# The first attention of a two-layer kernel: block-diagonal queries and values in place of masked spreading

**Profiler page.** One profiled execution on the slowest core, in us unless ns is written; L12 is line 12 of the kernel. 1 busy time (PEld: TensorE's weight loads), 2 busy tenths in 40 slices (PEclk: granted clock), 3 DMA queues, 4 the chain that ended last, 5 costly groups with the idle time before them and its releaser, 6 DMA issues.

```text
span 177.8 us, 3601 instructions; the slowest of 8 cores (171.9 to 177.8 us)
## 1 busy us (share of the span) xinstructions
PE 142.1 (80%) x1176; PEld 92.9 (52%) x1176; DVE 87.9 (49%) x192; ACT 88.4 (50%) x174; POOL 39.3 (22%) x64
## 2 busy tenths in 40 slices
PE   5754899997930999988698078999985889999980
PEld 1532888755920363654462033434333379899970
DVE  1639624436359848754287346677413244222143
ACT  0084428964458446431544129778860276533533
POOL 4063310799602007400501202221100000000000
PEclk9978579999985599999999659999999799999999
DMA  3910000000516999200021630000000000000001
GB/s 125 223 57 0 4 2 0 2 0 4 58 13 67 293 300 420 120 2 0 0 83 56 161 111 29 0 4 0 4 0 0 0 2 4 2 0 4 0 0 30
DMA packets 12346, 9.67 MB, mean 54 GB/s; under 512 B 8689, under 2 KB 11001, under 8 KB 11817
## 3 DMA queue, kind: packets, MB, share of 16 engines
q1 hardware_dynamic: 12185, 9.32, 18.8%
q10 hardware_dynamic: 144, 0.13, 0.2%
HBM read 8.46 MB, written 0.98 MB: 53 GB/s over the span
## 4 chain that ended last, share of the span: by engine, by line
PE 56%; DMA 13%; DVE 10%; ACT 8%; issue 7%; SPq 3%; ACTq 1%; DVEq 0%
PE ps L822 8%; PE ps L803 7%; PE ps L476 6%; PE ps L675 5%; PE ps L687 5%; PE ps L650 3%; PE ps L522 3%; DMA Qs<-q_scratch 3%; PE ps L542 3%; PE ps L518 3%; DMA v_scratch<-vb 3%; DMA Vblk<-v_scratch 2%; DMA wqkvT_sb<-wqkvT 2%; PE ps L538 2%; DMA k_scratch<-U 2%
## 5 line engine op out<-in xcount | busy, mean ns | idle before, releaser
L476 PE MATMUL ps<-idle 128*128 128x512 bf16 x92 | 26.5, 446 | 9.2 <-DMA Vblk<-v_scratch 7.3
L1319 DVE TENSOR_REDUCE neg_max<-ps 128x2 f32<-128x1024 f32 x16 | 19.2, 1222 | 10.2 <-PE ps L650 10.2
L1022 ACT ACTIVATE probs<-ps 128x512 f32<-128x512 f32 x32 | 18.4, 596 | 9.9 <-PE ps L675 9.2
L476 PEld LDWEIGHTS ps<-idle 128*128 128x128 bf16 x92 | 9.8, 110 | 22.2 <-issue 16.0
L1042 ACT ACTIVATE Z<-ps,late_sb 128x256 f32<-128x256 f32 x32 | 13.1, 475 | 10.4 <-PE ps L803 10.3
L822 PE MATMUL ps<-w_sb,Z 128*128 128x128 f32 x128 | 15.6, 276 | 0.5 <-ACT Z L1042 0.5
L822 PEld LDWEIGHTS ps<-w_sb,Z 128*128 128x128 f32 x128 | 15.2, 192 | 1.3 <-issue 0.9
L803 PE MATMUL ps<-M,w_sb 128*128 128x256 f32 x64 | 15.1, 381 | 0.0
L650 PE MATMUL ps<-states,Qs 128*128 128x512 bf16 x32 | 10.3, 410 | 5.3 <-DMA Qs<-q_scratch 4.6
L675 PE MATMUL ps<-Qs,states 128*128 128x256 bf16 x64 | 12.5, 287 | 1.1 <-ACT Qs L1011 0.7
L1413 DVE SCALAR_TENSOR_TENSOR sq<-ps,weight,sq 128x128 f32<-128x128 f32 x16 | 5.5, 350 | 15.5 <-PE ps L822 15.3
(11 more groups left out here) (211 smaller groups left out, 237.9 us busy)
## 6 DMA issues: line engine op xcount, KB each, us to landing
w_sb<-w SPq DMA_DIRECT2D x4, 1024.0 KB, 12.7
Z<-row_of SPq DMA_DIRECT2D x1, 864.0 KB, 16.2
states<-k_scratch SPq DMA_DIRECT2D x3, 288.0 KB
Qs<-q_scratch SPq DMA_DIRECT2D x3, 144.0 KB
k_scratch<-U SPq DMA_DIRECT2D x3, 128.0 KB
xT_sb<-xT SPq DMA_DIRECT2D x1, 256.0 KB, 3.9
x<-x_rows SPq DMA_DIRECT2D x1, 256.0 KB, 5.8
v_scratch<-vb SPq DMA_DIRECT2D x1, 256.0 KB, 5.0
```

Source lines behind the costliest of these rows:

```text
L476: nc.tensor.matmul(ps[:, bank, :], idle[:, 0:P], idle[:], start=True, stop=True)
L1022: nc.scalar.activation(probs[:, g % 2, k, j:j + 2, :].rearrange("p j t -> p (j t)"), ps[:, TILE_BANKS[k % 2], :], ACT.Exp).then_inc(s_prob ...
L1319: nc.vector.tensor_reduce(neg_max[:, p % 2, j * NQ:(j + 1) * NQ], ps[:, 2 * (u % 2):2 * (u % 2) + 2, :], AX, ALU.max, negate=True).then_in ...
```

**Timings so far.**

| what | value |
| --- | --- |
| time, median of 3 runs | 181.15 us (180.24 to 181.63) |
| time of the profiled execution | 179.35 us |
| its span, slowest core | 177.8 us (all cores 171.9 to 177.8) |
| busy: PE, DVE, ACT, POOL | 142.1, 87.9, 88.4, 39.3 us |
| chain that ended last: PE, DMA, DVE, ACT, issue | 56%, 13%, 10%, 8%, 7% |
| first step of the rotations ends on VectorE | 25.55 + 0.69 us |
| scores begin on TensorE | 42.98 us |
| the values are in the block layout, first weighted products | 57.65 us, 63.36 us |
| last weighted products begin | 71.23 us |
| result of the first attention copied from PSUM | 79.40 us |
| first scores of the second attention after its loads | 103.21 us |

**Computes.**

```python
x = L0_attn_query                                   # (4, 512, 128)
x = layernorm(x + attn(x));  x = layernorm(x + ffn(x))
# attn: 8 heads of 16, attention over the heads of one token (i, j), 4 circuits
qkv = query @ W_qkv.T + b_qkv
qq, kq, vq = (normed * exp(1j * phases) for q, k, v)
q_ent, k_ent = entangle(qq), entangle(kq)           # 3 rounds over the heads
coh = jnp.exp(1j * jnp.angle(jnp.sum(vq, axis=2, keepdims=True)))
for c in range(CIRCUITS):
    pattern = jnp.einsum('bsid,bsjd->bsij', jnp.conj(qa), ka)
    scores = jnp.abs(mod) ** 2 * SCALING
    probs = jax.nn.softmax(scores, axis=-1)
    w = jnp.sqrt(probs + 1e-12) * jnp.cos(coh_phase)
    co = jnp.einsum('bsij,bsjd->bsid', w.astype(jnp.complex64), vq) * coh
    amp = jnp.clip(jnp.abs(co), ERR_MIN, 1.0)
    final += sup_w[c] * amp * jnp.exp(1j * jnp.mod(jnp.angle(co), TWO_PI))
return jnp.real(final).reshape(B, S, E) @ W_out.T + b_out
# ffn: pre-norm attention (16 heads of 8, softmax over 512 tokens), then an
# 8-expert top-2 mixture with hidden size 512, each with a residual
```

**Modification.** Block-diagonal queries and values, one product per token for the scores, circuits summed by a product.

The queries of a token are laid out block-diagonal over the four quarters (`Qblk`), copied there head by head at the end of the rotations by ScalarE (two quarters) and VectorE (two), and one product over all 128 partitions gives a token index of all quarters its 32 rows by 16 columns of wanted scores, 128 products in all. The squares are one unmasked instruction per half and their sum one addition. The weights are not spread: they are transposed as they are (one instruction per half), and GpSimd instead writes the values block-diagonal over four token columns (`Vblk` from `Vc`) before they are needed. There are 128 weighted products of 32 by 32 by 64 in place of 32 of 128 by 64 by 128. The four circuits are summed by 32 products with a constant matrix (`fold`). The normalising and signs of the values move ahead of the first step of the rotations on ScalarE, VectorE and in the order of GpSimd, so their trip through DRAM and the weight loads behind it start earlier. The factor by the phase is multiplied into `woutT`. Dummy products are cut: 16 to 10, 14 to 4 and 25 to 4.

```diff
...
-        Vblk = sb("Vblk", [P, GROUPS, NT * QD])
-        (sqm,) = within(Z[1], (GROUPS, QH, T4, 2))
...
-        amp, mag, sgn = within(probs, (GROUPS, HC), (SLOTS, HC), (SLOTS, HC))
+        Vblk = sb("Vblk", [P, NT, ROWS_Y, COLS_X, QD])
+        Qblk = sb("Qblk", [P, QH, NT, P])
...
+        mag, sgn, ampT, Vc, sqs = within(probs, (TILES, ROWS_Y, COLS_X, QD), (TILES, ROWS_Y, COLS_X, QD),
+                                         (ROWS_Y, CIRCUITS, QH, NT), (NT, ROWS_Y, QD), (2, ROWS_Y * COLS_X // 2, 2, QH))
...
-        WARM = (7, 0, 16, 14, 3, 2, 7, 0, 6, 12, 0, 25)
+        WARM = (7, 0, 10, 4, 3, 2, 7, 0, 6, 12, 0, 4)
...
-            sp.wait_ge(s_clear_v, 1)
             for q in range(NT):
-                sp.dma_start(Vblk[BLK * q:BLK * (q + 1), :, QD * q:QD * (q + 1)],
-                             v_scratch[q].rearrange("j (t g) d -> (j t) g d", t=T4)).then_inc(s_v, 16)
+                sp.dma_start(Vc[:, q].rearrange("p y d -> p (y d)"),
+                             v_scratch[q].rearrange("j (a y) d -> a j (y d)", y=ROWS_Y)).then_inc(s_v, 16)
             n = N_EXP // 2
...
-            sp.wait_ge(s_expin, 2)
+            sp.wait_ge(s_state, STEPS)
...
-            nc.gpsimd.memset(Vblk[:], 0.0).then_inc(s_clear_v, 1)
+            nc.gpsimd.memset(Qblk[:], 0.0).then_inc(s_clear_q, 1)
...
-            pool.wait_ge(s_top, 1)
-            nc.gpsimd.tensor_scalar(U3[:, 0:2, QH - 1, :], U[1][:, :, QH - 1, :], 1.0, None, ALU.mult).then_inc(s_top_last, 1)
             pool.wait_ge(s_vinv, 1)
             vh = vb[:].rearrange("p t (h d) -> p (t h) d", d=QD)
             nc.gpsimd.tensor_tensor(vh, vh, vn[:].unsqueeze(2).to_broadcast([P, NT * QH, QD]), ALU.mult).then_inc(s_vn, 1)
+            pool.wait_ge(s_top, 1)
+            nc.gpsimd.tensor_scalar(U3[:, 1, QH - 1, :], U[1][:, 1, QH - 1, :], 1.0, None, ALU.mult).then_inc(s_top_last, 1)
+            pool.wait_ge(s_clear_q, 1)
+            pool.wait_ge(s_top_last, 1)
+            for q in range(NT):
+                r = slice(BLK * q, BLK * (q + 1))
+                nc.gpsimd.tensor_scalar(Qblk[r, QH - 1, q, :], U[1][r, 0, QH - 1, :], 1.0, None, ALU.mult).then_inc(s_top_block, 1)
+                pool.wait_ge(s_top_block, q + 1)
...
+            nc.gpsimd.tensor_scalar(woutT[:], woutT[:], trig[:, A_PHASE2:A_PHASE2 + 1], None, ALU.mult).then_inc(s_wout, 1)
             pool.wait_ge(d_ident, 16)
             nc.gpsimd.tensor_scalar(ident_b[:], ident[:], 1.0, None, ALU.mult).then_inc(s_identb, 1)
-            spread = amp[:].rearrange("p g (c j t) -> p g (c j) t", t=T4, c=CIRCUITS)
-            for k, g in enumerate(HALF_G):
-                pool.wait_ge(s_root, k + 1)
-                e2 = ex[:, g].rearrange("p g c j -> p g (c j)")
-                for t in range(1 + ACT_COLUMNS[k], T4):
-                    ins = nc.gpsimd.tensor_tensor(spread[:, g, :, t], e2,
-                                                  tmask[:, t:t + 1].unsqueeze(2).to_broadcast([P, GROUPS // 2, BLK]), ALU.mult)
-                ins.then_inc(s_spread_last, 1)
-            pool.wait_ge(s_sgn, N_AV // 2)
-            pool.wait_ge(s_weights, 1)
-            s4 = sgn[:, 0:HALF_SLOTS, :].rearrange("p g (c n) -> p g c n", c=CIRCUITS)
-            then(nc.gpsimd.tensor_tensor(s4, s4, sup_cos[:].unsqueeze(1).unsqueeze(3).to_broadcast([P, HALF_SLOTS, CIRCUITS, BLK]),
-                                         ALU.mult))
-            nc.gpsimd.tensor_tensor(s4[:, :, 0, :], s4[:, :, 0, :], s4[:, :, 1, :], ALU.add)
-            then(nc.gpsimd.tensor_tensor(s4[:, :, 2, :], s4[:, :, 2, :], s4[:, :, 3, :], ALU.add))
-            nc.gpsimd.tensor_tensor(meas[:, 0].rearrange("p i t g -> p g (i t)"), s4[:, :, 0, :], s4[:, :, 2, :],
-                                    ALU.add).then_inc(s_meas_first, 1)
+            pool.wait_ge(s_v, NT * 16)
+            for x in range(COLS_X):
+                ins = nc.gpsimd.tensor_scalar(Vblk[:, :, :, x].rearrange("p q y d -> p (q y) d"),
+                                              Vc[:].rearrange("p q y d -> p (q y) d"), xmask[:, x:x + 1], None, ALU.mult)
+            ins.then_inc(s_vspread, 1)
...
-            sv = ps[:, 0:4, :].rearrange("p k (g n) -> p (k g) n", n=2 * BLK)
             pe.wait_ge(s_swapped, N_CHUNK - 1)
             pe.wait_ge(s_swapped_dve, 1)
-            for half in HALF_G:
-                for g in range(half.start, half.stop):
+            pe.wait_ge(s_blocks, N_CHUNK)
+            pe.wait_ge(s_blocks_dve, N_CHUNK)
+            pe.wait_ge(s_top_block, NT)
+            def scores(h):
+                for at, (y, x) in enumerate(product(range(ROWS_Y)[HALVES[h]], range(COLS_X))):
+                    for tile in range(TILES):
+                        n = tile * BLK + x * ROWS_Y + y
+                        mm = nc.tensor.matmul(ps[BLK * tile:BLK * (tile + 1), SCORE_BANKS[h], at * 2 * QH:(at + 1) * 2 * QH],
+                                              Qblk[:, :, :, n].rearrange("p i q -> p (i q)"),
+                                              U3[:, 1:3, :, n], start=True, stop=True)
+                mm.then_inc(s_scores, 1)
+            scores(0)
+            scores(1)
+            def weighted(h, pair):
+                for y in range(ROWS_Y)[HALVES[h]]:
                     for q in range(NT):
-                        r = slice(BLK * q, BLK * (q + 1))
-                        mm = nc.tensor.matmul(sv[r, g, :], Qt[r, g::GROUPS], Kt[r, :, g::GROUPS], start=True, stop=True)
-                mm.then_inc(s_scores, 1)
-            pe.wait_ge(s_v, NT * 16)
+                        for tile in range(TILES)[PAIRS_OF_TILES[pair]]:
+                            r = slice(BLK * tile, BLK * (tile + 1))
+                            at = (y - HALVES[h].start) * VBLK
+                            mm = nc.tensor.matmul(ps[BLK * q:BLK * (q + 1), av_bank(h, tile), at:at + VBLK],
+                                                  ampT[r, y, :, :, q].rearrange("r c i -> r (c i)"),
+                                                  Vblk[r, q, y].rearrange("r x d -> r (x d)"), start=True, stop=True)
+                mm.then_inc(s_av, 1)
             warm(WARM[2], 7)
-            for u, groups in enumerate(AV_GROUPS):
-                if u == N_AV // 2:
-                    warm(WARM[11], 7)
-                pe.wait_ge(s_ampT, u + 1)
-                for k in range(PER_BANK):
-                    for side in range(2):
-                        g = groups.start + 2 * k + side
-                        mm = nc.tensor.matmul(ps[64 * side:64 * (side + 1), AV_BANKS[u], k * HC:(k + 1) * HC], Vblk[:, g, :],
-                                              ampT[:, g, :], start=True, stop=True)
-                mm.then_inc(s_av, 1)
+            pe.wait_ge(s_vspread, 1)
+            pe.wait_ge(s_ampT, 1)
+            weighted(0, 0)
+            weighted(0, 1)
+            warm(WARM[11], 3)
+            pe.wait_ge(s_ampT, 2)
+            weighted(1, 0)
+            weighted(1, 1)
+            pe.wait_ge(s_fold, 1)
+            for pair in range(2):
+                pe.wait_ge(s_sgn, 3 + pair)
+                for d in range(QD):
+                    mm = nc.tensor.matmul(ps[2 * BLK * pair:2 * BLK * (pair + 1), ROW_BANK, d::QD],
+                                          sgn[:, PAIRS_OF_TILES[pair], :, :, d].rearrange("p g y x -> p (g y x)"), fold[:],
+                                          start=True, stop=True)
+                if pair == 0:
+                    warm(WARM[3], 6)
+            mm.then_inc(s_rows_ps, 1)
...
-                for i in range(QH):
-                    for side in range(2):
-                        row = (2 * half + side) * T4 * HALF_SLOTS
-                        mm = nc.tensor.matmul(ps[row:row + T4 * HALF_SLOTS, 2, i * 64:(i + 1) * 64],
-                                              meas[:, half, i].rearrange("p t g -> p (t g)"), ident[:, 64 * side:64 * (side + 1)],
-                                              start=True, stop=True)
-                mm.then_inc(s_rows_ps, 1)
...
+            def blocks(c):
+                act.wait_ge(s_clear_q, 1)
+                act.wait_ge(s_state, STEPS - N_CHUNK + c + 1)
+                for q in range(NT // 2):
+                    r = slice(BLK * q, BLK * (q + 1))
+                    ins = nc.scalar.activation(Qblk[r, GATES[c], q, :], U3[r, 0, GATES[c], :], ACT.Copy)
+                ins.then_inc(s_blocks, 1)
...
+            act.wait_ge(s_vss, 1)
+            nc.scalar.activation(vn[:], vn[:], ACT.Ln).then_inc(s_act, 1)
+            act.wait_ge(s_act, 3)
+            nc.scalar.activation(vn[:], vn[:], ACT.Exp, scale=-0.5).then_inc(s_vinv, 1)
             for step in range(STEPS):
                 factors(step)
                 if step and step + N_CHUNK - 1 < STEPS:
                     squared(step + N_CHUNK - 1)
-                if step == 4:
-                    act.wait_ge(s_vss, 1)
-                    nc.scalar.activation(vn[:], vn[:], ACT.Ln).then_inc(s_act, 1)
-                    act.wait_ge(s_act, 3)
```

(167 more changed lines are left out.)

112 lines of the change are left out of this document (38 added, 74 removed).

**Predicted.** The first attention (42.98 to 79.40 us) was taken as the bound, as no later stage starts before it ends; its copy near 71 comes 8 to 9 us earlier. 181.15 less 8.7 is 172.5 us, 8 in 10 between 168 and 178.

**Effect.** Run time stayed within half a per cent, up by 0.48%.

The changed kernel takes 181.37 us (median of 20 runs), the kernel before, over the same number of runs, 180.46 us: the ratio is 1.0048 (95% interval 1.0027 to 1.0068). It is half a per cent slower, where 172.5 us and 5% faster were forecast; the time lies outside the range of 168 to 178 us. In some executions the cores of one die show a lower granted clock and the time is some per cent longer: ratios leave them out, and of the kernel with late weights further down only one execution of four was free of it. The spans of the cores are 175.5 to 178.8 us, against 171.9 to 177.8 us before. The experiments further down were timed in two other series, in which the kernel before took 180.28 and 180.26 us; differences from the 181.37 us of the changed kernel are therefore good to about 0.3 us.

The account below looks back on a forecast made before the run.

Parts of the forecast that it names:

- Removed work: First attention: values' wait, spreading (4.4 us) and circuit-sum chain go; masked squares 4.3 us become two 0.4 us instructions; transposes (4.7) quarter.
- The work in front of the first rotation step: Work moved ahead of that step fits into VectorE's 4.83 us wait there, so the step hardly moves.
- The score products: First attention: 128 products, 256 instructions at 34 ns each, take 8.7 us, from 45 to 53.7.
- the way to a slower kernel that I had named: Score products' strided weight loads overlap by two only: 110 ns each, 28 us, time about 192 us; chance of slower 0.07.
- The start of the scores: Ahead of the first attention: block-layout copies put ScalarE's last rotation steps and the scores back some 2 us, to 45.
- The sum of the circuits by products: End of the first attention: magnitude, clip and sign end at 69, the sum at 70.5, the copy starts near 71.
- a term put at nothing: Behind the copy of the first attention's result: the rest of the kernel keeps its length.

**Why the prediction was wrong.**

**The outcome and its cause.** The stage that was rewritten, from the first score product to the copy of its result, did get shorter, by 7.2 us (36.4 to 29.2). Nothing was gained because it begins 6.3 us later and because 1.9 us were lost behind it. That it did not get shorter by the 10 us and more that were forecast is mainly one new group of instructions, the products that sum the four circuits: 7.5 us where 2.2 us were reckoned. With 15 of 16 of them left out the kernel took 173.89 us, 7.5 us less than the changed kernel and 3.5% less than the kernel before. The second cause is clears on GpSimd that held VectorE: with those moved, the kernel took 177.74 us, 3.6 us less.

**Removed work: right.** The forecast said that squares, spreading, transposes and the wait for the values go. The masked squares fell from 4.3 to 0.8 us, the transposes from 4.7 to 1.4 us, the spreading (4.4 us on ScalarE alone) is gone, the 7.34 us wait for the values too.

**The work in front of the first rotation step: right.** It was to fit into 4.83 us in which VectorE waited; the step starts at 25.34 us, before at 25.55.

**The score products: right in sum, wrong in shape.** 8.7 us were forecast; first to last they take 7.6 us (49.27 to 56.88). An instruction comes every 21 ns (2.67 us for 128) in place of 34, with loads from words 512 bytes apart over 128 partitions, so the way to a slower kernel that I had named, some 110 ns an instruction because too few overlap, did not come here. It came in the sum of the circuits, where I had not looked for it. But between the two halves of the scores TensorE stands for 2.09 us, though nothing in the program holds it. With the clears of the key store moved, the scores started 2.5 us earlier on the mean of the eight cores and this stop grew from 2.9 to 4.0 us. With all clears moved it was 4.2 us, and with the expert weights then loaded after the scores 0.8 us, while stops of 5.23 and 3.88 us appeared in the weighted products, under the transfers.

The trace shows what ends these stops. The DMA has a queue of kind "instruction"; its packets hold 16 KB each (queue 8, in the profile of the changed kernel: packets, MB, share of the engines):

```profile
q8 instruction: 11, 0.18, 0.4%
```

On the slowest core such a packet lands at 52.58 us and TensorE goes on with the second half of the scores at 54.03; another lands at 67.49, and the last weighted products start at 68.89, after a stop of 1.92 us. With the weights loaded late, packets land at 62.06 and 69.88 us and the two long stops end at 63.37 and 71.31. So it is on every core of these kernels: the stop ends 1.2 to 1.6 us after the packet. TensorE waits for its own instructions. That the transfers of data hold the packets back is read from the lengths: between the score halves 0.7 to 1.1 us with idle DMA engines and 1.5 to 4.2 us in the changed kernel, over the eight cores. The stop before the last weighted products, 0.5 to 2.2 us, came with the engines idle (share 0.02 from 66 to 70 us). The Trainium skill's page "Runtime: NRT & Kernel Launch", section "Instruction fetch mechanics", says that instructions come by DMA in blocks of 256, of 16 KiB. The trace agrees: the packets have that size, and a half of the scores is 128 weight loads and 128 matmuls. The page also says that this fetch is mostly hidden; here it was not, and the measurement decides.

**The start of the scores: the step that failed first.** I had put it at 45 us, 2 us late, for the block copies. It came at 49.27 us. The program places a small tensor-scalar instruction on VectorE (the constant for the sum of circuits) between two rotation steps, and it took 3.05 us because GpSimd was clearing memory; on each of the eight cores it ended within 0.04 us of the end of the clear. With the clears elsewhere it took 0.30 us. Four block copies took 2.67 us in the same way, and 1.11 us without the clear; the scores then started at 44.69 us, as forecast. The trace of the kernel before had held the warning:

```profile
12.64 2.31 POOL L387 TENSOR_TENSOR sq<-masks_sb,trig 128x896 f32<-128x896 f32 x1
13.60 1.38 DVE L1106 TENSOR_SCALAR cos_m<-trig 128x21 f32<-128x21 f32 x1
...
36.69 3.51 POOL L411 MEMSET states<- 64x4096 uint32 x1 [0.18 <-POOL Qs L408]
37.55 0.69 DVE L1137 TENSOR_TENSOR U<-ps,M 128x512 f32<-128x512 f32 x1 [1.66 <-ACT M L889]
```

A tensor-scalar of 128 by 21 elements took 1.38 us (13.60 to 14.98 us) while a GpSimd product ran until 14.95 us. I had costed each of these instructions by its size. The Trainium skill, page "SBUF — State Buffer", section "SBUF: two separate sides", says that VectorE and GpSimd share one pair of ports, locked for a whole instruction while the other fully blocks, and that VectorE needs the pair only in its two-port modes or, beside a GpSimd instruction that reads SBUF, with two inputs in SBUF. The trace agrees as far as it goes: the copies and the tensor-scalars waited, while a multiplication of a PSUM and an SBUF operand ran its normal 0.69 us beside a clear (37.55 us above). No row shows in which mode an instruction ran.

**The sum of the circuits by products: the step that cost most.** It was to end 1.5 us behind the last signs (69 and 70.5 us); it ended 7.1 us behind them (71.35 and 78.41). I took 34 ns an instruction from the earlier products with an identity matrix, 64 of them in 2.2 us. Those wrote 32 columns of the array each, and neighbours wrote different ones. The new ones write 64 columns each, and 16 products (32 instructions) in a row write the same 64. They come every 115 to 117 ns. It is not the clock: at a granted clock of 0.92 a half took 3.70 us, at 0.50 it took 3.73 us. It is not the strided weights: with an order in which neighbours write different halves of the columns, the same 64 instructions on the same data took 3.89 us, 61 ns each. That is also what the weighted products of 64 columns took before (32 in 1.97 us, 62 ns), which alternated as well:

```profile
63.36 1.97 PE L585 MATMUL ps<-ampT,Vblk 128*64 128x128 f32 x32
```

That kernel took 177.39 us, 4.0 us less than the changed one. Not all of this is the order, as it also puts the four dummy products, which had kept TensorE for 1.75 us between the halves, ahead of the last signs. The Trainium skill, page "TensorEngine Tiling (Array Packing)", section "Key Properties", says that different tiles of the array load weights and multiply in parallel. The factor of two between the two orders (117 and 61 ns, two tiles of 128 by 64) agrees.

**What was lost behind: a term put at nothing.** I had let the rest of the kernel keep its length. On the slowest cores it grew by 1.9 us, and 1.6 of them lie right behind the copy, up to the first products on the layer norm's output (78.51 to 86.31 us, before 79.40 to 85.61). There the granted clock was 0.50 until 83 us, where it had been 1.00, and the output projection took 1.93 us for 1.13:

```profile
81.61 1.93 PE L618 MATMUL ps<-woutT_sb,measTT 128*128 128x128 f32 x8
...
81.72 1.13 PE L613 MATMUL ps<-woutT_sb,measTT 128*128 128x128 f32 x8 [0.52 <-ACT measTT L967]
```

In the kernel with the other order of the products the clock was back at 0.98 from 76 to 82 us, the projection took 1.13 us, and this stretch 6.5 us for 7.8. Having 27 more dummy products in two places did not cure it: the clock stood at 0.50 again from 78 us on, and the kernel took 3.6 us more.

**The account.** The copy of the result was forecast at 71 us and came at 78.5, 7.5 us late. The scores began 4.3 us late (49.3 for 45); by the last signs 2.4 us were left of this (71.35 for 69), as the scores and what follows them were shorter than reckoned; the sum of the circuits then added 5.6 us (7.1 for 1.5), and the copy followed it 0.4 us sooner. The time came out 8.9 us above the forecast: these 7.5 us, the 1.9 us behind the copy and 0.3 us because the forecast took off 8.7 us where its own steps give 8.4, less 0.7 us because the kernel before took 180.46 us here and not 181.15. The two causes were taken away one at a time; a kernel without both was not tried.

**What to carry to other kernels.**

A matmul's price depends on its neighbour: before counting small products at the rate of earlier ones, see whether both sets are as wide and whether neighbours write different columns, and alternate them where you can. Dummy products that stand between two groups on the path cost their time too. When an instruction moves to another place in the program, look at what GpSimd does there: a small VectorE copy or tensor-scalar on SBUF can last as long as GpSimd's clear. A long run of very short matmuls can outrun the fetch of TensorE's instructions, and heavy transfers make those stops longer; here moving the transfers alone only moved the stops.

**What the hardware showed that was not expected.**

- A matmul with its weight load came every 21 ns (128 in 2.67 us, 128 by 32 weights, 16 columns moving), with weights 512 bytes apart. With 32 by 32 weights and 64 columns moving one came every 13 ns (112 in 1.48 us).
- Behind 128 of them TensorE stopped, over the eight cores for 0.7 to 1.1 us with idle DMA engines and for 1.5 to 4.8 us after transfers that filled them, and went on 1.2 to 1.6 us after a 16 KB packet of the instruction queue had landed. In the kernel before, 256 matmuls that came every 29 ns (7.47 us), at a DMA share of 0.43, ran on without such a stop.
- Products with weights of 64 columns, all written to the same 64 columns, came every 115 to 117 ns at both levels of the clock, and every 61 ns where neighbouring products alternated between two sets of 64.
- A 0.30 us VectorE instruction took 3.05 us beside a GpSimd clear of only 3 partitions.
